# Graph network kernel: reordered loads, layer 0 statistics, row sums and layer 2 banks

## The edit

It moves adjacency tile 1 ahead of x on SyncE's queue and x blocks 1 to 3 onto ScalarE's. VectorE computes the statistics of these blocks while GpSimd works on layer 0's power. Of 17 filler products on TensorE after the first five, 14 stay, the last four spread. Gamma and beta come as two more rows of the b1 product, in place of two of their own. The row-sum products go behind the first W2 product, and VectorE's additions of tiles are later. For blocks 5 to 7 layer 2's products stand ahead of `second`. The right half of layer 2's sum lies in two banks, 256 columns each, with a copy released for each; `xn` is turned in one bank. Low halves of layer 3 go behind the pre-activations, and the residual is made by VectorE instead of GpSimd.

```diff
+
+        sum2 = [(acc2[0][:, :], slice(0, HALF)), (acc2[1][:, 0:PAIR], slice(HALF, HALF + PAIR)),
+                (acc1[1][:, 0:PAIR], slice(HALF + PAIR, N))]
...
@@ -211,8 +214,8 @@
                               t_in["x"][ks[0] * P:(ks[-1] + 1) * P, :].rearrange("(k p) d -> p k d", p=P)).then_inc(sem, 16)
 
             sp_.dma_start(in0[:, :], t_in["in0"][0:N0, 0:begin["b1"]]).then_inc(in0_in, 16)
-            nodes(EARLY, x_in)
             tile(1)
+            nodes(LATE, x_late_in)
             sp_.dma_start(w0[:, 0:G0 * E0], t_in["w10"]).then_inc(w10_in, 16)
...
@@ -282,8 +285,8 @@
 
             def layer0_bias():
 
-                pe.wait_ge(l0_b1_in, 16)
-                mm(mlp[:, D + 1:D + 1 + G0 * C0], b1rows[:, :], in0[0:G0 * C0, begin["eye"]:begin["eye"] + G0 * C0],
+                pe.wait_ge(l0_b1_in, 32)
+                mm(mlp[:, D + 1:D + 1 + NROW], b1rows[:, :], in0[0:NROW, begin["eye"]:begin["eye"] + NROW],
                    start=True, stop=True).then_inc(l0_b1_mm, 1)
 
...
-            def gamma_beta():
-
-                pe.wait_ge(l2_in, 16)
-                pe.wait_ge(ones_ready, 1)
-                for i in range(2):
-                    last = mm(acc2[0][:, i:i + 1], gb_row[:, i * D:(i + 1) * D], ones[0:1, 0:1], start=True, stop=True)
-                last.then_inc(gb_mm, 1)
-
...
@@ -375,25 +370,29 @@
 
             def xn_turn(k):
                 pe.wait_ge(xn_done, k + 1)
-                if k >= 4 and k % 2 == 0:
-                    pe.wait_ge(xnT_copied, k // 2 - 1)
-                last = nc.tensor.transpose(blk(acc1[k // 2 % 2], k % 2), blk(xn, k), ident[:, :])
+                if k >= 2 and k % 2 == 0:
+                    pe.wait_ge(xnT_copied, k // 2)
+                last = nc.tensor.transpose(blk(acc1[0], k % 2), blk(xn, k), ident[:, :])
                 if k % 2:
                     last.then_inc(xnT_mm, 1)
 
             def a2_main(g, j):
 
+                parts = sum2[0:1] if g == 0 else sum2[1:]
                 pe.wait_ge(v2_hi, j + 1)
-                mm(acc2[g][:, :], blk(v2H, j), half(adjH[:, j, :], g), start=j == 0, stop=False)
+                for dst, c in parts:
+                    mm(dst, blk(v2H, j), adjH[:, j, c], start=j == 0, stop=False)
                 pe.wait_ge(v2_lo, j + 1)
-                mm(acc2[g][:, :], blk(v2L, j), half(adjH[:, j, :], g), start=False, stop=False)
-
-            def a2_fine(g, js, last):
-
+                for dst, c in parts:
+                    mm(dst, blk(v2L, j), adjH[:, j, c], start=False, stop=False)
+
+            def a2_fine(part, js, last):
+
+                dst, c = sum2[part]
                 for j in js:
                     pe.wait_ge(lo_ready, LOWS.index(j) + 1)
                     pe.wait_ge(v2_hi, j + 1)
-                    done = mm(acc2[g][:, :], blk(v2H, j), half(adjL[:, j, :], g), start=False, stop=last and j == js[-1])
+                    done = mm(dst, blk(v2H, j), adjL[:, j, c], start=False, stop=last and j == js[-1])
                 if last:
                     done.then_inc(a2_mm, 1)
 
...
                 pe.wait_ge(v3_hi, j // 2 + 1)
-                if q == NQ - 1 and j == 0:
-
-                    pe.wait_ge(nb_copied, 2)
+                if j == 0:
+
+                    pe.wait_ge(nb_copied, NQ if q == 2 else 2)
...
             layer0_gather()
-            layer0_bias()
-            keep_busy(turn, 7)
+            keep_busy(turn, 1)
             a1_tile(1, 0)
             a1_tile(1, 1)
+            keep_busy(turn, 1)
+            layer0_hidden(0)
+            keep_busy(turn, 1)
+            layer0_hidden(1)
+            keep_busy(turn, 1)
             spread_eps()
-            layer0_hidden(0)
-            layer0_hidden(1)
+            layer0_bias()
+            layer0_hidden(2)
             a1_tile(2, 0)
-            gamma_beta()
-            for g in range(2, G0):
-                layer0_hidden(g)
+            layer0_hidden(3)
             a1_tile(2, 1)
+            layer0_hidden(4)
             pe.wait_ge(eps_ready, 1)
             for k in EARLY:
                 eps_tile(k)
@@ -487,10 +489,11 @@
             a1_tile(0, 1)
             hidden(0)
             hidden(1)
-            row_sums()
+            fold_weights()
             hidden_turn(0)
             hidden(2)
             second(0)
+            row_sums()
             hidden_turn(1)
             hidden(3)
             second(1)
@@ -498,24 +501,22 @@
             hidden_turn(2)
             hidden(5)
             second(2)
-            fold_weights()
             for k in range(3, NB):
                 hidden_turn(k)
                 if k + 3 < NB:
                     hidden(k + 3)
+                if k >= 5:
+                    a2_main(0, k - 3)
+                    a2_fine(0, [(0, 3, 4)[k - 5]], False)
                 second(k)
-                a2_main(0, k - 3)
+                if k < 5:
+                    a2_main(0, k - 3)
                 xn_turn(k - 3)
-                if k == 3:
-                    a2_fine(0, [0], False)
-                if k == 5:
+                if k == 6:
                     pe.wait_ge(ws_done, 1)
                     a2_main(1, 0)
-                if k == 6:
-                    a2_fine(0, [3], False)
-                if k == 7:
-                    a2_fine(0, [1, 4], False)
             a2_main(0, 5)
+            a2_fine(0, [1], False)
             xn_turn(5)
             a2_fine(0, [2, 5], False)
             a2_main(1, 1)
@@ -523,20 +524,21 @@
             self_part(1)
             a2_main(1, 2)
             a2_main(0, 6)
+            a2_main(1, 3)
             xn_turn(6)
-            a2_main(1, 3)
             self_part(2)
             xn_turn(7)
             a2_main(0, 7)
             a2_fine(0, [6, 7], True)
             a2_main(1, 4)
+            neighbour_part(0)
             a2_main(1, 5)
-            neighbour_part(0)
             neighbour_part(1)
             self_part(3)
             a2_main(1, 6)
             a2_main(1, 7)
             a2_fine(1, range(NB), True)
+            a2_fine(2, range(NB), True)
             neighbour_part(2)
             neighbour_part(3)
...
         def _(act):
             a = nc.scalar.activation
 
-            act.dma_start(by_block(x[:, LATE[0] * D:(LATE[-1] + 1) * D]),
-                          t_in["x"][LATE[0] * P:(LATE[-1] + 1) * P, :].rearrange("(k p) d -> p k d", p=P)).then_inc(x_late_in, 16)
-            act.dma_start(b1rows[:, :], t_in["in0"][0:G0 * C0, begin["b1"]:begin["b1"] + P]).then_inc(l0_b1_in, 16)
+            act.dma_start(by_block(x[:, EARLY[0] * D:(EARLY[-1] + 1) * D]),
+                          t_in["x"][EARLY[0] * P:(EARLY[-1] + 1) * P, :].rearrange("(k p) d -> p k d", p=P)).then_inc(x_in, 16)
+            act.dma_start(b1rows[0:G0 * C0, :], t_in["in0"][0:G0 * C0, begin["b1"]:begin["b1"] + P]).then_inc(l0_b1_in, 16)
+            act.dma_start(b1rows[G0 * C0:, :], t_in["rows"][HID + D:HID + 3 * D].rearrange("(r d) -> r d", d=D)).then_inc(l0_b1_in, 16)
             act.dma_start(ident[:, :], t_in["ident"]).then_inc(small_in, 16)
             act.dma_start(s20[N0:N0 + 1, :, :].rearrange("m g d -> m (g d)"), t_in["in0"][0:1, begin["b2"]:begin["b2"] + G0 * D]).then_inc(b2_in, 16)
             act.dma_start(eps1[:, :], t_in["L1_gnn_epsilon"].partition_broadcast(1)).then_inc(eps_in, 16)
-            act.dma_start(gb_row[:, :], t_in["rows"][HID + D:HID + 3 * D].partition_broadcast(1)).then_inc(l2_in, 16)
             act.dma_start(b1in[0:LOROW + 1:LOROW, 0:HID], t_in["L1_gnn_b1"].partition_broadcast(2)).then_inc(bias_in, 16)
             act.dma_start(b1in[0:LOROW + 1:LOROW, HID:], t_in["rows"][HID:HID + D].partition_broadcast(2)).then_inc(bias_in, 16)
 
...
-                a(two(xnT, q), two(acc1[q % 2], 0), ACT.Copy).then_inc(xnT_copied, 1)
+                a(two(xnT, q), two(acc1[0], 0), ACT.Copy).then_inc(xnT_copied, 1)
 
             def self_copy(q):
                 act.wait_ge(p1_mm, q + 1)
                 a(two(z, q), two(pair_bank[q], 0), ACT.Copy).then_inc(p1_copied, 1)
 
             def nb_copy(q):
-                act.wait_ge(a2_mm, q // 2 + 1)
-                a(two(nbT, q), two(acc2[q // 2], q % 2), ACT.Copy).then_inc(nb_copied, 1)
+                act.wait_ge(a2_mm, max(q, 1))
+                a(two(nbT, q), (two(acc2[0], 0), two(acc2[0], 1), sum2[1][0], sum2[2][0])[q], ACT.Copy).then_inc(nb_copied, 1)
 
 
             def softplus_abs(q):
...
                     square(k + 3)
-                if k == 5:
-                    xnT_copy(0)
+                if k in (4, 6):
+                    xnT_copy(k // 2 - 2)
                 if k == NB - 1:
                     nc.scalar.preload_act_table_set("natural_log_exp_and_others")
-                    xnT_copy(1)
             xnT_copy(2)
...
 
+            dve.wait_ge(x_in, 16)
+            ln1_stats(EARLY)
+            ln1_moments(EARLY, 0)
             dve.wait_ge(l0_pow, 1)
             v.tensor_tensor(di0[:, :], vpow[:, 0:G0], nz0[:, :], ALU.mult).then_inc(l0_own, 1)
```

(84 more changed lines are left out.)

## What the kernel has to compute

```python
h = relu(norm(x)); x = x + L0(h, A)   # 5 small graph convolutions on nodes 0 to 24 only, 128 -> 256 -> 128
h = relu(norm(x)); x = x + W2 @ silu(rms(W1 @ (eps * h + A @ h) + b1)) + b2            # 128 -> 512 -> 128
h = relu(norm(x)); xn = norm(h) * gamma + beta
x = x + softplus(xn @ Wself + (I - s_out * A * s_in) @ xn @ Wneigh)   # s: (sums of A by row, column) ** -0.5
h = relu(norm(x)); x = x + relu(s_in * A * s_in @ (h @ W3.T + b3))
```

## The kernel as it stood

| what | value |
|---|---|
| median of 3 runs | 98.15 us (97.79 to 98.99) |
| profiled execution's own time | 98.32 us |
| its span, slowest core (core 3) | 96.4 us |
| spans of the eight cores | 94.1, 96.3, 94.2, 96.4, 94.6, 94.1, 94.2, 95.5 us |
| mean granted clock of the eight | 0.990, 0.965, 0.999, 0.965, 0.982, 0.996, 0.994, 1.000 |
| core 3 busy: TensorE, VectorE, ScalarE, GpSimd | 86.6, 71.8, 54.1, 33.5 us |
| chain that ended last | TensorE 73%, VectorE 11%, ScalarE 6%, issue 4%, GpSimd 3% |

### Its profile

The page is one execution under the profiler, slowest core; times in us unless marked ns, Lnnn a source line. Parts: engine busy times, 40 slices in busy tenths (PEclk is TensorE's granted clock), DMA queues, the critical chain, the costliest instruction groups (busy, mean ns, idle before and its releaser), DMA issues.

```text
span 96.4 us, 1582 instructions; the slowest of 8 cores (94.1 to 96.4 us)
## 1 busy us (share of the span) xinstructions
PE 86.6 (90%) x474; PEld 67.6 (70%) x474; DVE 71.8 (74%) x241; ACT 54.1 (56%) x124; POOL 33.5 (35%) x70
## 2 busy tenths in 40 slices
PE   4999899999999999999999797699999699589950
PEld 3677369578874669888988585488798479468930
DVE  5745774699769796888879887977839699852591
ACT  0084896441990647758785553583549896461210
POOL 0053400000004103656456496733000696496000
PEclk9999997558999999999999999999999999999999
DMA  1989999999830000000000000000000000000033
GB/s 51 167 276 325 306 315 322 335 350 258 153 134 0 0 0 0 3 0 0 7 0 0 0 3 0 0 0 10 0 0 0 0 0 0 0 0 7 0 109 109
DMA packets 4408, 7.81 MB, mean 81 GB/s; under 512 B 391, under 2 KB 2733, under 8 KB 4400
## 3 DMA queue, kind: packets, MB, share of 16 engines
q1 hardware_dynamic: 3694, 7.37, 26.0%
q10 hardware_dynamic: 706, 0.34, 1.4%
HBM read 7.19 MB, written 0.52 MB: 80 GB/s over the span
## 4 chain that ended last, share of the span: by engine, by line
PE 73%; DVE 11%; ACT 6%; issue 4%; POOL 3%; ACTq 0%; POOLq 0%; DVEq 0%
PE acc L257 10%; PE mlp L373 8%; PE turn L362 4%; PE acc L248 4%; PE acc L396 4%; PE acc L387 4%; PE acc L389 4%; PE hid L304 3%; PE acc L251 3%; PE acc L249 3%; PE turn L315 3%; PE turn L244 3%; PE acc L272 2%; PE hid L248 2%; PE hid L339 2%
## 5 line engine op out<-in xcount | busy, mean ns | idle before, releaser
L1143 POOL TENSOR_TENSOR rs<-ve,power 128x2 f32<-128x2 f32 (+3 forms) x7 | 6.5, 926 | 33.0 <-DVE ve L800 22.1
L248 PE MATMUL acc<-adjH,v2H 128*128 128x256 f32 (+1 forms) x30 | 11.4, 380 | 1.8 <-ACT v2H L635 1.8
L257 PE MATMUL acc<-raw,h 128*128 128x512 f32 x20 | 10.8, 655 | 0.4 <-ACT h L590 0.4
L251 PE MATMUL acc<-adjH,v2L 128*128 128x256 f32 (+1 forms) x30 | 10.2, 341 | 0.0
L765 DVE TENSOR_TENSOR adjL<-raw,adjH 128x1024 fp32r<-128x1024 f32 x8 | 9.7, 1216 | 0.6 <-ACT adjH L587 0.6
L587 ACT ACTIVATE adjH<-raw 128x1024 fp32r<-128x1024 f32 x8 | 8.4, 1045 | 3.0 <-DMA raw<-in_adjT 3.0
L249 PE MATMUL acc<-adjL,v2H 128*128 128x256 f32 (+1 forms) x30 | 10.0, 334 | 0.0
L373 PE MATMUL mlp<-weights,sT 128*128 128x128 f32 x64 | 8.8, 281 | 0.0
L244 PE MATMUL turn<-still 128*128 128x512 f32 x22 | 7.5, 492 | 1.4 <-DVE still L815 1.4
L248 PEld LDWEIGHTS acc<-adjH,v2H 128*128 128x128 f32 x30 | 5.7, 189 | 3.4 <-ACT v2H L635 2.2
L697 ACT ACTIVATE sT<-turn 128x512 f32<-128x512 f32 x8 | 4.8, 596 | 5.7 <-PE turn L362 5.7
(11 more groups left out here) (199 smaller groups left out, 217.3 us busy)
## 6 DMA issues: line engine op xcount, KB each, us to landing
raw<-in_adjT SPq DMA_DIRECT2D x8, 512.0 KB, 14.9
w<-in_w SPq DMA_DIRECT2D x2, 640.0 KB, 11.1
weights<-in_weights SPq DMA_DIRECT2D x1, 448.0 KB, 16.9
out<-w SPq DMA_DIRECT2D x3, 128.0 KB, 1.9
x<-in_x ACTq DMA_DIRECT2D x1, 256.0 KB, 2.9
w<-in_L_gnn_W SPq DMA_DIRECT2D x1, 256.0 KB, 16.6
rows<-in_rows SPq DMA_DIRECT2D x1, 256.0 KB, 15.4
x<-in_x SPq DMA_DIRECT2D x1, 192.0 KB, 5.6
```

The lines of the kernel that those rows point to most:

```text
L248: mm(dst, sH, mH, start=start, stop=False)
L251: return mm(dst, sL, mH, start=False, stop=stop)
L257: last = mm(acc1[g][:, :], blk(h1, j), half(raw[:, j, :], g), start=j == ORDER[0], stop=j == ORDER[-1])
L1143: return gp.tensor_tensor(dst, src, power[0:dst.shape[0], 0:n], ALU.pow)
```

## A guess before measuring

The prediction took TensorE to bound most of the span, its chain of waits running from 10 to 75 us. Start, middle and tail gains gave 98.15 - 1.5 - 1.2 - 1.1 = 94.35 us, predicted as 94.4 us, range 92.4 to 96.6.

## Measured

Run time went up by 4.5%.

The changed kernel takes 102.33 us (101.19 to 102.65, 4 runs) beside 97.97 us before (97.12 to 98.99): ratio 1.0454, 95% interval 1.033 to 1.0578. It is slower. In some executions the cores of one die show a lower granted clock and the kernel takes longer; the ratio leaves such executions out, while the medians in the experiments hold them.

What follows compares the result with a forecast made beforehand.

Steps and rivals of the forecast that it cites:

- the start: Up to layer 1's first hidden product: earlier normalised block, fewer TensorE products and VectorE row sums; 1.5 us less in all.
- the middle: Layer 2 products fill the gap where TensorE waited for the copy of the turned hidden block; 1.2 us less.
- the tail: Pre-activations ahead of low halves on VectorE, one 0.33 us neighbour copy off the path; 1.1 us less.
- additions leaving VectorE's path: Ahead of the first hidden block: two of four whole-tile row sums leave VectorE's path, 2.4 us.
- VectorE is nearly full there: Middle: VectorE has little room and takes over row sums from earlier, so only 1.2 us was counted.
- The shift of x: Start: VectorE statistics move into the time of layer 0's power, so the shift is ready near 7.3 us.
- The normalised block: Start: ScalarE's first one waits last for the table load, over at 8.10 us; 1.3 us sooner than 9.46 us.
- Unchanged in the likeliest case: Half-clock stretch on the slowest cores taken as unchanged; cores without it are about 2 us shorter.
- The way to slower that the prediction named: Six of seven early filler products gone: 1.2 GHz through the first aggregation, about 100 us; slower by over 2%: 0.05.

## Looking back

### Why the prediction was wrong

The prediction was 94.4 us, faster by 1.5 us at the start, 1.2 in the middle and 1.1 in the tail; measured were 102.33 us beside 97.97 us before. On the slowest cores the start (up to layer 1's first hidden product) took 0.81 us more, the middle (from there to the last copy of layer 2's neighbour sum) 4.53 us more, and the tail 1.45 us less. The step that failed first of all is the middle.

**The main cause.** The row sums moved behind the first W2 product. With the row sum part alone put back (its products, the degree steps, GpSimd's order and VectorE's additions), the time from the first hidden product to the last neighbour copy fell from 44.96 to 41.29 us, 3.67 of the 4.53 us that the change adds there. Of these, VectorE's later additions account for 0.80 us (44.16 us with them alone put back), and the products, with the degree steps that hang on them, for the other 2.87 us. What the additions give ahead of the first hidden product, about 1.4 us, stands against this.

**Why it costs.** The prediction spoke of the row sums as additions leaving VectorE's path, and put the move of their sixteen products on TensorE at nothing, without a reason. Where they stood, their 1.68 us were free: TensorE would have waited there for the first hidden block to pass the square, the power and the silu. The first W2 product comes 5.36 us after the first hidden product with them ahead of it, and 5.33 us without, though only 0.7 us of weight folding stands there now. Behind that product they stand between it and the next turn, and the next W2 product is 1.73 us late. The degrees then come later too: their power, 1.66 us, meets the small powers of the pipeline in GpSimd's queue, VectorE waits 1.95 us for one of them (0.30 us before), and W2 of block 3 is late by another 1.0 us. These two shares are read from the traces and were not run apart. The Trainium skill, "Perfetto Trace Analysis", section "Tensor Engine Instruction (MATMUL, LD_WEIGHTS)", states that ScalarE, VectorE and GpSimd work through their instructions strictly in order; the trace agrees: the steps to the 0.54 us power, whose input VectorE had made by 47.8 us, begin at 49.31 us, when the 1.66 us one is over.

**Filling the gaps before W2.** The prediction counted 1.2 us from layer 2 products in three gaps of 0.7 us where TensorE waited for a copy. It did not ask what the products themselves wait for. They need a low half of the scaled `xn` that VectorE makes after the W2 product of the block before, so W2 of blocks 5 to 7 now waits on VectorE: the wait of 2.1 us turned into one of 2.9 us. With only these products put behind W2 again the middle took 43.88 us, 1.08 less. With the row sum part put back as well it took 40.45 us, so these two are the whole loss there. The prediction's remark that VectorE is nearly full there should have been followed round the loop, 3.8 us a block.

**The start.** Expected were 1.5 us less; the first hidden product came 0.2 us later on the mean (33.69 after 33.51 us). The shift of x was made from 7.28 us, as forecast. But ScalarE's two table loads, which the prediction left where they were, began 1.06 us later, at 6.18 instead of 5.12 us; it was still issuing its eight transfers till 6.15 us (5.08 before). The timeline of the changed kernel (ACTq is ScalarE issuing):

```profile
5.02 1.13 ACTq L584 DMA_DIRECT2D b1in<-in_rows  x1
...
6.18 1.28 ACT L648 ACT_TABLE_LOAD   x1 [6.18 <-issue]
...
7.28 0.16 DVE L808 TENSOR_TENSOR sh<-nm,rs 128x3 f32<-128x3 f32 x1 [0.15 <-POOL rs L1156]
...
7.88 1.28 ACT L651 ACT_TABLE_LOAD   x1
...
9.18 1.26 ACT L592 ACTIVATE h<-x,sh,rs 128x128 f32<-128x128 f32 x3
```

The normalised block came at 9.18 us (9.46 before, 8.1 expected). On every core of the changed kernel it comes 3.0 us after the first table load begins, and that beginning lies between 4.70 and 7.40 us, on the mean 6.03 us against 5.11 us before. The mean first aggregation product came 0.8 us sooner (9.74 against 10.57 us on eight cores), and layer 0's hidden sum 1.7 us later (18.71 against 16.97). Layer 0's small products did not start sooner with it (12.83 after 12.75 us on the mean), as their weights now land at 12.03 us where they landed at 11.12; on the slowest core they wait for them till 12.77 us. The last of them now stand behind the aggregation's second tile and start 1.8 us later (18.39 after 16.63 us). VectorE's order then carries the delay on. The two row sum additions that left VectorE ahead of the first hidden product do help there: among the kernels with the new start it comes at 33.4 to 33.7 us on the mean where they have left, at 34.8 to 35.3 us where they are put back. That is about 1.4 us, where 2.4 were counted, and it takes back part of what the same move costs in the middle. The two effects on the start cancel. With start and middle as before, so that only the tail and the banks changed, the kernel took 96.98 us beside 98.76 us, and the first hidden product came at 33.63 us; with the new start in it as well, 34.80 us, and the four times lay between 97.67 and 100.35 us beside 98.55 us.

**The clock.** "Unchanged in the likeliest case" did not hold. In the profiled executions the granted clock fell on three of eight cores before, from 14 us on, and on five changed, on three of them by 12 us. One of these, core 7 (windows: stretch, length, busy us of TensorE, its weight loads, VectorE, ScalarE, GpSimd, then granted clock, DMA share, GB/s):

```profile
8.00:10.00 2.00, 1.44 (x7) 0.70 (x5) 0.96 (x6) 1.97 (x4) 0.00 (x0) 1.00 0.98 311
10.00:12.00 2.00, 0.97 (x2) 0.50 (x3) 1.61 (x12) 1.99 (x5) 0.56 (x1) 0.82 1.02 286
12.00:14.00 2.00, 2.00 (x5) 0.81 (x3) 0.16 (x1) 1.94 (x6) 0.45 (x1) 0.50 0.88 321
```

TensorE was partly idle from 8 us, and from 12 us the clock was at 0.50, 1.2 GHz. The Trainium skill, "TensorE: Matmul & The Clock Gate", Part 1, has the half rate as the resting state, which activity lifts; the trace agrees, 0.50 after the idle stretch and, once TensorE is busy throughout, 0.83 from 14 to 16 us and 1.00 behind that. Idle time alone does not tell which core falls: on core 4 TensorE was busy 0.69 us from 10 to 12 us, and the clock stayed at 1.00. The way to slower that the prediction named, about 100 us by the clock alone, is not what happened: the slowest core stood at the half clock from 16 to 22 us before and changed alike, and it lost 0.81 us ahead of the first hidden product and 4.53 us between that and the last neighbour copy. With start and tail of the changed kernel, the middle of before and seven filler products in place of one, the clock fell on one core of eight and the time was 97.79 us; how much of that is the filler stays open.

**The tail.** This step held, and was sized a little low. 1.1 us were expected and 1.45 us measured: from the last neighbour copy to the end 20.94 us before, 19.49 us changed, and 19.5 us again with start and middle as before. The pre-activation of the third pair starts 0.65 us after the last neighbour copy (81.48 after 80.83 us) where it started 2.30 us after it (77.79 after 75.49 us). The tail's parts (the pre-activations moved ahead, the copy split over two banks, the residual on VectorE) were not run apart.

### What to carry to other kernels

Work in a pipeline is free only where its engine would have waited; before moving it, look at what the trace shows waiting at the old place, and whether the new place stands between two steps of the recurrence. A product put into a gap brings its own wait: ask which engine makes its operand and whether that engine waits in turn for what comes after the gap. A change of many parts is to be timed in parts: here a gain of 1.45 us in the tail was hidden under 4.5 us lost in the middle.

### What the runs showed that I had not expected

- The middle of the kernel repeats to about 0.1 us from core to core, while the first hidden product of one kernel lies anywhere from 32.3 to 40.2 us in one execution. Stage times settled what the medians of four runs could not.
- One core sets the metric: with the row sums put back the middle was 3.67 us shorter, and yet three of four times lay at 102.8 to 103.3 us, since in the profiled one a single core stood at the half clock from 10 us to past 22 us. The fourth was 99.37 us.
- In the changed kernel ScalarE takes 0.24 to 2.71 us to issue one transfer at the start, and its first table load behind them begins anywhere from 4.70 to 7.40 us.
- VectorE's later additions, 2.4 us of them moved behind the first hidden product, cost 0.8 us there and give 1.4 us ahead of it. A single power of 1.66 us on GpSimd does more harm: W2 of block 3 falls back 1.0 us with it, as far as the trace tells.
